# Routing and dispatch in a mixture-of-experts layer: one slot assignment after all the logits, or one for each group of token tiles

### What is the reference?

```
logits = xf @ router_w + router_b                  # 4 experts
probs = softmax(logits)
top_p, top_i = top_k(probs, 2)                     # two experts for each token
top_p = top_p / sum(top_p)
h = silu(xf @ w1[e]) * (xf @ w3[e])                # 256 -> 1024
expert_out = h @ w2[e]                             # 1024 -> 256
out = sum over the two experts of gate * expert_out
```

### What was edited?

- Each expert gets a region of 17 x 256 slots of its own in `moe_xs`, so that a token's slot needs only the counts of earlier tokens. The slots of a group of three tiles are worked out as soon as that group's logits are there: the counts come from TensorE, by matmuls with a triangular and an all-ones matrix that run over all earlier tiles, and the group's six scatters are issued at once.
- A row is stored in `moe_xs` as two fp16 halves (high and low) of 256 values. They are made before the scatter; the block loop turns the halves with eight fp16 transposes in place of four fp32 ones, and ScalarE copies both in one operation; VectorE's subtraction in the loop is gone.
- An expert's slots are dealt in units of 128. Pairs of units of one expert make 32 whole blocks, what is left makes two blocks with one unit of each of two experts: 34 blocks. In those two the first two products run in matmuls of 128 columns, twice as many.
- The array `moe_xs` has 68 x 256 rows in place of 36 x 256, of the same 1024 bytes, and all of it is filled with zeros in the tokenizer.
- The weights are split between the groups; the gates are worked out after the slots, from the difference of two logits; the index with which the next layer gathers the results is worked out in block 0.

```diff
-        ZERO = s.sb("ZERO", [P, 2, D], F32)
+        ZERO = s.sb("ZERO", [P, 2, 2 * D], F16)
...
                     load(it * 2 + par, par)
             sp.wait_ge(pads, 6)
-            with sp.Fori(0, NBLK) as j:
+            with sp.Fori(0, ROWS // BS) as j:
                 sp.dma_start(XS[bass.ds(j * BS, BS), :].rearrange("(c p) d -> p c d", p=P), ZERO[:]).then_inc(rows_zero, 16)
...
 E4, F = 4, 1024
 FC = F // P
 BS = 2 * P
-NBLK = 36
-ROWS = NBLK * BS
-BIG = 1.0e6
+NBLK = 34
+WHOLE = 32
+NHALF = 2 * NBLK
+EDGES = 2 * E4 - 1
+REG = 17 * BS
+ROWS = E4 * REG
 MAGIC = 12582912.0
...
             sp.wait_ge(scattered, 16 * NSCAT)
 
+            def first(half):
+                return sp.value_load(TAB[0:1, 1, bass.ds(half, 1)], min_val=0, max_val=ROWS - BS)
+
             def load(j, par):
-                sp.dma_start(XG[:, par], rows(XS, j * BS)).then_inc(xg[par], 16)
+                if not isinstance(j, int) or j < WHOLE:
+                    sp.dma_start(XG[:, par], rows(XS, first(j * 2))).then_inc(xg[par], 16)
+                    return
+                for c in range(2):
+                    sp.dma_start(XG[:, par, c], XS[bass.ds(first(j * 2 + c), P), :]).then_inc(xg[par], 16)
 
...
-            pool.wait_ge(slots, 1)
-            pool.wait_ge(norm, GRPS)
             for i in range(NT):
+                if i % GT == 0:
+                    pool.wait_ge(low_rows, i // GT + 1)
+                    pool.wait_ge(slots, i // GT + 1)
                 n = B if i == CLS else P
                 for a in range(2):
-                    pool.indirect_dma_start(out=XS[:, :], out_offset=bass.IndirectOffsetOnAxis(ap=SLOTI[0:n, a, i:i + 1], axis=0),
-                                            in_=XN[0:n, i, :], in_offset=None).then_inc(scattered, 16)
+                    pool.indirect_dma_start(out=XS[:, :], out_offset=bass.IndirectOffsetOnAxis(ap=SLOTX[0:n, a, i:i + 1], axis=0),
+                                            in_=HALF[0:n, i].rearrange("p h d -> p (h d)"), in_offset=None).then_inc(scattered, 16)
...
-            def x_high(j, par):
+            ahead = {3: (0,), 4: (1,), 5: (2,), 6: (3,), 7: (4, 5), 8: (6,), 9: (7,), 10: range(8, NM)}
+            for g in range(GRPS):
+                act.wait_ge(norm, g + 1)
+                nc.scalar.activation(HALF[:, tiles(g), 0], XN[:, g % 3], ACT.Copy).then_inc(high_rows, 1)
+                keep(g, g % 2, False)
+                for m in ahead.get(g, ()):
+                    high_weights(m)
+            act.wait_ge(apart, 1)
+            nc.scalar.activation(EX[:], DD[:], ACT.Exp).then_inc(rex, 1)
+
+            def x_halves(j, par):
                 act.wait_ge(xt, j + 1)
-                nc.scalar.activation(XTH[:, par], PT[:], ACT.Copy).then_inc(xh, 1)
+                nc.scalar.activation(XT[:, par], PT[:], ACT.Copy).then_inc(xh, 1)
...
                     for k in range(2):
-                        mm = nc.tensor.matmul(PR_[:, bass.ds(i * E4, E4)], XTF[:, par, k, t * P:(t + 1) * P], RW[:, k], start=(k == 0), stop=(k == 1), skip_group_check=True)
+                        mm = nc.tensor.matmul(RL[par][:, t * E4:(t + 1) * E4], XTF[:, par, k, t * P:(t + 1) * P], RW[:, k], start=(k == 0), stop=(k == 1), skip_group_check=True)
                 mm.then_inc(rl, 1)
 
             pe.sem_inc(rl, CR)
             pe.sem_inc(xtf, CR)
-            for n in range(GRPS):
+            def rank(g):
+                a, b = g * GT, (g + 1) * GT
+                pe.wait_ge(chosen, g + 1)
+                nc.tensor.matmul(R[:, a:b], SQ[:, 0], M[:, a:b], start=True, stop=False, skip_group_check=True)
+                nc.tensor.matmul(R[:, a:b], SQ[:, 1], EREG[:].rearrange("p (n e) -> p n e", n=1).broadcast_to([P, GT, E4]), start=False, stop=(g == 0), skip_group_check=True)
+                for t in range(b - 1):
+                    at = max(a, t + 1)
+                    mm = nc.tensor.matmul(R[:, at:b], SQ[:, 1], M[:, t:t + 1].broadcast_to([P, b - at, E4]), start=False, stop=(t == b - 2), skip_group_check=True)
+                mm.then_inc(ranked, 1)
+                for t in range(a, b):
+                    mm = nc.tensor.matmul(PY[1][:, 0:E4], SQ[:, 1], M[:, t], start=(t == 0), stop=(t == NT - 1), skip_group_check=True)
+                if b == NT:
+                    mm.then_inc(counted, 1)
+
+            pe.wait_ge(sq16, 3)
+            logits(0, 0, False)
+            for n in range(1, GRPS):
                 logits(n, n % 2, False)
-            pe.wait_ge(ranked, 1)
-            pe.wait_ge(sq16, 1)
-            for a in range(2):
-                mm = nc.tensor.matmul(PR_[:, 256 + a * E4:256 + (a + 1) * E4], SQ[:, a], TOT16[:], start=(a == 0), stop=(a == 1), skip_group_check=True)
-            mm.then_inc(ranked, 1)
+                rank(n - 1)
+            rank(GRPS - 1)
             pe.wait_ge(wl, NM)
             pe.wait_ge(table, 1)
...
             def turn(j, par):
-                pe.wait_ge(xg[par], (j - par) * 8 + 16)
+                pe.wait_ge(xg[par], (j - par) * 8 + (32 if isinstance(j, int) and j >= WHOLE else 16))
                 if not isinstance(j, int) or j >= 1:
-                    pe.wait_ge(xl, j)
-                for c in range(2):
-                    for k in range(2):
-                        mm = nc.tensor.transpose(PT[:, k, c * P:(c + 1) * P], XG[:, par, c, k * P:(k + 1) * P], ID[:])
+                    pe.wait_ge(xh, j)
+                for c, h, k in itertools.product(range(2), repeat=3):
+                    mm = nc.tensor.transpose(PT[:, h, k, c * P:(c + 1) * P], XG[:, par, c, h * D + k * P:h * D + (k + 1) * P], IDH[:])
                 mm.then_inc(xt, 1)
 
             def expert(j):
-                return pe.value_load(TAB[0:1, bass.ds(j, 1)], min_val=0, max_val=E4 - 1)
+                halves = range(2) if isinstance(j, int) and j >= WHOLE else range(1)
+                return [pe.value_load(TAB[0:1, 0, bass.ds(j * 2 + c, 1)], min_val=0, max_val=E4 - 1) for c in halves]
 
             def up(j, par, fp, e):
                 u = j * 4 + fp
                 for b0, WH, WL, done, used in ((0, W1H, W1L, h1, sg), (2, W3H, W3L, h3, prod)):
                     if not isinstance(j, int) or u >= 2:
                         pe.wait_ge(used, u - 1)
-                    for i in range(2):
+                    wide = BS // len(e)
+                    for i, (c, ec) in itertools.product(range(2), enumerate(e)):
                         n = 0
                         for k in range(2):
-                            at = bass.ds(e * 2048 + (k * F + (2 * fp + i) * P), P)
+                            at = bass.ds(ec * 2048 + (k * F + (2 * fp + i) * P), P)
                             for W, X in ((WH, XTH), (WH, XTL), (WL, XTH)):
-                                mm = nc.tensor.matmul(P13[:, b0 + fp % 2, i * BS:(i + 1) * BS], W[:, at], X[:, par, k], start=(n == 0), stop=(n == 5), skip_group_check=True)
+                                mm = nc.tensor.matmul(P13[:, b0 + fp % 2, i * BS + c * wide:i * BS + (c + 1) * wide], W[:, at], X[:, par, k, c * wide:(c + 1) * wide], start=(n == 0), stop=(n == 5), skip_group_check=True)
                                 n += 1
...
                 for f in range(FC):
-                    at = bass.ds(e * 2048 + f * D, D)
...
         def _(dve):
             st.vector(nc, dve)
-            with dve.Fori(0, GRPS) as m:
-                for t in range(GT):
-                    i = m * GT + t
-                    ins = nc.vector.tensor_scalar(XN[:, i], H[:, i, :], st.MEAN[:, bass.ds(i, 1)], st.RSTD[:, bass.ds(i, 1)], ALU.subtract, ALU.mult)
+            def normalise(g):
+                if g >= 3:
+                    dve.wait_ge(turned, g - 2)
...
             count = [0]
+
+            def low_half(g):
+                dve.wait_ge(high_rows, g + 1)
+                nc.vector.tensor_tensor(HALF[:, tiles(g), 1], XN[:, g % 3], HALF[:, tiles(g), 0], ALU.subtract).then_inc(low_rows, 1)
+
+            low_half(0)
 
...
+            def choose(g):
+                now = tiles(g)
+                lg = LG[:, now]
+                dve.wait_ge(rl, CR + g + 1)
+                link(nc.vector.tensor_tensor(lg, RL[g % 2][:, 0:GT * E4].rearrange("p (n e) -> p n e", e=E4), each(RB[:]), ALU.add))
+                link(nc.vector.tensor_tensor(LESS[:, 0], lg.rearrange("p n (j i) -> p n j i", j=1).broadcast_to([P, GT, E4, E4]),
+                                             lg.rearrange("p n (j i) -> p n j i", i=1).broadcast_to([P, GT, E4, E4]), ALU.subtract))
+                link(nc.vector.tensor_tensor(LESS[:, 1], LESS[:, 0], TIE, ALU.is_ge))
+                link(nc.vector.tensor_reduce(RK[:, now], LESS[:, 1], AX.X, ALU.add))
+                nc.vector.scalar_tensor_tensor(out=M[:, now], in0=RK[:, now], scalar=1.5, in1=VALID[:, now].rearrange("p (n e) -> p n e", e=1).broadcast_to([P, GT, E4]), op0=ALU.is_lt, op1=ALU.mult).then_inc(chosen, 1)
+                for a in range(2):
```

(178 more changed lines are left out.)

106 lines of the change are left out of this document (54 added, 52 removed).

### Where does the old version spend its time?

How to read it: one execution, slowest core, us unless ns; L and a number is a source line. 1 busy time by engine, 2 the same in 40 slices (tenths; PEclk the granted TensorE clock), 3 DMA queues, 4 the chain that set the end, 5 groups by cost and what they waited for, 6 DMA issues and landing times. The chain is left out here.

```text
span 2091.7 us, 48283 instructions
## 1 busy us (share of the span) xinstructions
PE 1730.2 (83%) x17458; PEld 1301.7 (62%) x17475; DVE 1217.5 (58%) x2456; ACT 1021.6 (49%) x1525; POOL 527.7 (25%) x549
## 2 busy tenths in 40 slices
PE   7999946899998650089999999999349999996597
PEld 6888833566655450078888888888335566663255
DVE  4888855778877324033333333333467777764897
ACT  5777733666664223033333333333226666653697
POOL 3333322222221007700000000000253434310486
PEclk9999977999999655589999999999769999997799
DMA  8500041111110107311110011100432222211011
GB/s 271 179 2 2 1 144 31 30 28 35 29 33 20 46 0 244 117 32 36 35 30 30 30 39 32 30 30 26 126 101 61 72 72 59 71 40 46 25 37 39
DMA packets 113474, 120.77 MB, mean 58 GB/s; under 512 B 15761, under 2 KB 101281, under 8 KB 113057
## 3 DMA queue, kind: packets, MB, share of 16 engines
q1 hardware_dynamic: 107040, 101.71, 15.5%
q0 software_dynamic: 6272, 16.85, 2.6%
HBM read 56.03 MB, written 31.53 MB: 42 GB/s over the span
## 5 line engine op out<-in xcount | busy, mean ns | idle before, releaser
L1737 DVE TENSOR_REDUCE at_MX<-at_BANKS 128x4 f32<-128x1024 f32 (+1 forms) x224 | 267.5, 1219 | 104.4 <-PE at_BANKS L1315 104.4
L2314 DVE SCALAR_TENSOR_TENSOR moe_XN<-moe_P,moe_XN 128x512 f32<-128x512 f32 x144 | 99.6, 692 | 360.1 <-PE moe_P L2178 360.1
L1091 ACT ACTIVATE at_PT<-at_BANKS 128x1024 f32<-128x1024 f32 (+1 forms) x256 | 227.1, 916 | 165.6 <-PE at_BANKS L1348 162.8
L2094 ACT ACTIVATE moe_XN<-moe_P 128x512 f32<-128x512 f32 x144 | 86.0, 597 | 325.0 <-PE moe_P L2178 325.0
L2191 PE MATMUL moe_PY<-moe_W2H,moe_XN 128*128 x1152 | 200.3, 273 | 2.3 <-DVE moe_XN L2318 2.3
L2178 PE MATMUL moe_P<-moe_XN,moe_W1H 128*128 128x256 f16 x1152 | 197.7, 274 | 3.2 <-DVE moe_XN L2307 1.5
L2178 PE MATMUL moe_P<-moe_XN,moe_W3H 128*128 128x256 f16 x1152 | 197.2, 273 | 0.0
L2178 PE MATMUL moe_P<-moe_XN,moe_W1L 128*128 128x256 f16 x576 | 157.7, 274 | 0.0
L2178 PE MATMUL moe_P<-moe_XN,moe_W3L 128*128 128x256 f16 x576 | 157.4, 273 | 0.0
L2191 PE MATMUL moe_PY<-moe_W2L,moe_XN 128*128 x576 | 157.1, 273 | 0.0
L892 POOL DMA_INDIRECT at_YG<-moe_ys,SLOTI x2 | 1.7, 853 | 602.1 <-POOLq L66 601.8
(11 more groups left out here) (388 smaller groups left out, 4221.0 us busy)
## 6 DMA issues: line engine op xcount, KB each, us to landing
tok_X<-in_x SPq DMA_DIRECT2D x48, 256.0 KB, 3.7
moe_RAW<-in_w SPq DMA_DIRECT2D x12, 1024.0 KB, 6.1
moe_xs<-tok_ZERO SPq DMA_DIRECT2D x36, 256.0 KB, 2.5
moe_XG<-moe_xs SPq DMA_DIRECT2D x36, 256.0 KB, 2.7
moe_ys<-moe_YB SPq DMA_DIRECT2D x36, 256.0 KB, 2.2
at_KBA<-at_ZK SPq DMA_DIRECT2D x2, 4096.0 KB, 18.2
at_QS<-at_RH SPq DMA_DIRECT2D x128, 32.0 KB
at_QS<-at_RH SPq DMA_DIRECT2D x64, 64.0 KB
```

What stands on the lines that cost most here:

```text
L1091: nc.scalar.activation(PT[:, p % 4, :, 0:w_], slots.at(f"T{p}")[:, :, 0:w_], ACT.Exp, scale=SCALE).then_inc(pt, 1)
L1737: nc.vector.tensor_reduce(out, src, AX.X, ALU.max).then_inc(mx, 1)
L2094: nc.scalar.activation(SG[:, fp % 2], P13[:, fp % 2], ACT.Silu, scale=1.0 / WS).then_inc(sg, 1)
L2314: nc.vector.scalar_tensor_tensor(out=GF[:, fp % 2], in0=P13[:, 2 + fp % 2], scalar=1.0 / WS, in1=SG[:, fp % 2], op0=ALU.mult, op1=ALU.mult ...
```

### What were the times without the change?

| | us |
|---|---|
| median of 3 runs | 2089.93 (2089.92 to 2093.03) |
| profiled execution | 2093.6 |
| its span | 2091.7 |
| TensorE (PE) busy | 1730.2 |
| VectorE (DVE) busy | 1217.5 |
| ScalarE (ACT) busy | 1021.6 |
| GpSimd (POOL) busy | 527.7 |

### What did the forecast say?

Two stretches were taken to set the time: TensorE waiting for the scatters before the blocks, and TensorE itself inside them. 2089.9 - 41 (overlap) - 33 (two blocks fewer) + 4 (mixed blocks) gave about 2020 us, range 1996 to 2046.

### Did it help?

Run time went down by 4.1%.

| | before | after |
|---|---|---|
| median, us | 2091.48 (2089.92 to 2095.73, 4 runs) | 2006.01 (2000.21 to 2009.83, 4 runs) |
| profiled execution, us | 2093.6 | 2000.21 |
| its span, us | 2091.7 | 1998.4 |

The ratio is 0.9586, with a 95% interval of 0.9558 to 0.9614: 85.5 us less, by the medians. The profiled execution is the fastest of the four, so a few us of the difference of the two spans (93.3) are spread between executions.

What follows compares the result with a forecast made beforehand.

Steps and rivals of the forecast that it cites:

- the overlap of the scatters with the logits: Before the blocks: scatters run beside the logits, so the blocks start near 852 us in place of 893, 41 us less.
- a round of the new chain: Before the blocks: choose, count, place, low half, one weight split, about 11 us in series; ten rounds and six scatters end near 847.
- the forecast's own 727 us: Before the blocks: the time near which the first slots were assumed to be there.
- the disturbance by the weight splits: Before the blocks: weight splits already ran beside the scatters, so the 1.55 us for each scatter holds their disturbance.
- Two blocks fewer: In the blocks: at 16.4 us a block, two fewer save 33 us.
- the transposes, the copies and VectorE's smaller part: In the blocks: transposes and copies change little, and VectorE, busy 73 of 200 us, doesn't feel its part.
- the mixed blocks: Two blocks with 96 matmuls twice as often at half width: cost between nothing and 21 us, taken as 4.
- The 32 more zero fills: In the tokenizer: at 0.87 us each they end near 110 us, long before its matmuls at 274, so cost nothing.
- The other side, a serial chain with rounds of 22 us: Before the blocks: engine waits make rounds 22 us, blocks start 69 us later, kernel near 2130 us; chance of slower 0.03.

### Why was the prediction right, and where its terms were off?

The prediction was 2020 us, in a range of 1996 to 2046; measured were 2006.0.

**The main cause, the overlap of the scatters with the logits, was forecast.** Before the change the 66 scatters ran after all logits and choices, from 787 to 889 us, and TensorE waited 114 us for the first rows. Now the first runs 17.1 us after the start of the mixture-of-experts stage and the last one 99 us later, and the head of the stage, up to the load of the first block's rows, shrank from 182.9 to 119.3 us. With the scatters held back until the last slot was known, and all else as changed, the head grew by 71.6 us and the kernel took 2074.5 us in place of 2006.0. So the whole of the 63.6 us is the overlap; what the change added to the serial work would without it have made the head 8 us longer than before.

**The step that was mis-sized there: "a round of the new chain I put at about 11 us".** A round is the choice of two experts for three tiles, their counting on TensorE, the slots, the low half of the rows and one weight split. From it came 41 us of gain in place of 63.6. A round with one split took 8.8 us (8.7 with no scatter beside it, in the run that held them back), and it doesn't set the pace: GpSimd, which needs 8.8 us for a group's six scatters when one of them is held up by VectorE, never waits for a slot after the first. The forecast let ten rounds of 11 us set the end of the head; since the rounds were shorter, the scatters themselves set it. With the first slots at the forecast's own 727 us minus the stage's earlier start of 7.6 us, 66 scatters at the 1.55 us of the kernel before give 822 us for their end, close to what came (817.7). That a scatter's time holds the disturbance by the weight splits was right: with VectorE's subtraction left out and a plain copy by ScalarE in its place, the 66 took 85.5 us in place of 99.1, and the kernel 14.1 us less, in part because the rounds became shorter too.

**Two blocks fewer save 33 us: right.** A block took 16.30 us before and 16.32 after, so two are 32.6 us. That the transposes, the copies and VectorE's smaller part change nothing was right as well.

**The step that was mis-sized here: the mixed blocks, "between nothing and 21 us; I take 4".** The range held; they cost 11.9 us. With these two blocks computed with one expert each, the kernel took 11.2 us less. The forecast looked at the width of the matmuls alone. Narrow matmuls in every block cost a block 1.2 us with one expert number; with two expert numbers they cost 7.3.

In the changed kernel's own trace the largest part of the 11.9 us is the pace of the narrow matmuls: the 384 of the two blocks took 28.5 us, 0.074 us each, where 0.057 us each, as with one expert number, would give 21.9, so 6.6 us less. Among them lies the arithmetic of the weight addresses, twice as much as in a whole block. Standstills of 0.22 and 2.58 us ahead of the two blocks make 2.8 us; around the longer one, from 1362.9 to 1365.6 us, the queue works off four table reads. The half width itself makes 0.8 us, and the last 48 matmuls of the stage, at a mean clock of 0.76 in place of 1.00, 1.7 us. Half clock stood behind the standstill of 2.58 us as well, but it cost nothing that can be seen. First the changed kernel, then the one with the scatters held back (a matmul with the idle time before it in brackets; a window of 5 us, in which the third number from the end is the granted clock):

```profile
1365.83 0.39 PE L2238 MATMUL moe_P<-moe_HALF,moe_W1H 128*128 128x128 f16 x2 [2.58 <-issue]
1365.00:1370.00 5.00, 4.17 (x51) 4.17 (x51) 0.43 (x1) 0.60 (x1) 0.00 (x0) 0.66 0.06 20
```

```profile
1437.01 0.28 PE L2239 MATMUL moe_P<-moe_HALF,moe_W1H 128*128 128x128 f16 x2 [2.57 <-issue]
1437.00:1442.00 5.00, 4.98 (x61) 4.00 (x62) 0.69 (x1) 0.60 (x1) 0.00 (x0) 1.00 0.01 3
```

With the clock at 0.66 or at 1.00 there, the time from the last load of rows to the next stage is the same 70.8 us.

**The 32 more zero fills cost nothing: right.** All 68 start by 108.4 us, and the layer behind the tokenizer starts its first load at 286.2 us, against 285.8 before.

**The other side, a serial chain with rounds of 22 us, didn't come.** A round took 8.8 us, waits between engines included; VectorE's wait for ScalarE's high weight half, 2.85 us, is the largest that returns in nearly every round.

What stays open: the stage started 7.6 us earlier in the profiled execution than before. The layer ahead of it, whose code is the same, took 414.5 us in place of 422.5; in the five profiled executions of the experiments it took 416.9 to 421.1 us. So most of this is spread between executions; whether any of it belongs to the change, no run shows. It isn't needed for the sum, since the head and the blocks give 83.6 of the 85.5 us.

### What carries over to other kernels?

When a long series of transfers must end before a stage can start, look at whether the first of them really needs the last result: working out the slots by groups, with a region for each expert, let the first of 66 scatters start 17 us into the stage in place of 79. To price such an overlap, work out both the series itself (count times spacing) and the chain that feeds it: the longer one sets the end, and here it was the series, by little. And when a block is split between two experts, count what TensorE's own queue gains in table reads (here 0.64 to 1.05 us each) and in address arithmetic (here 0.112 us for a register operation), not only the columns of its matmuls.

### What was not expected of the hardware?

- A matmul of 128 columns with its own weight load came every 0.057 us at full clock as long as the expert number was one for the block (17.49 us for a block, less 48 matmuls of 0.109 us, 0.45 us of transposes and 0.8 us of standstill, over 192), so the array does halve its time with the columns. It is the second runtime number for the weight addresses that TensorE couldn't hide: 3.4 us of standstill in each block in place of 0.8, and 0.066 us for a matmul at full clock.
- A standstill can be paid twice: with two expert numbers in every block, behind a gap of 3.9 us the 128-column matmuls came every 0.107 us for some 2.8 us, at a granted clock of 0.50, the lower of the engine's two levels (1.2 of 2.4 GHz). It needn't be: behind the gap of 2.57 us with the scatters held back, the clock stayed at 1.00.
- An indirect transfer on GpSimd took 0.97 us beside most of VectorE's operations, but one that began inside a 2.29 us operation on two SBUF inputs lasted until 0.84 us behind that operation's end.
- In TensorE's queue register operations followed one another at 0.112 us at the least, in each of the kernels looked at. With one to every two narrow matmuls they set the pace of the matmuls in stretches (0.075 us); with one to every four they didn't (0.057 us).
